# Scores of the two heads staggered by one pass, one exponential for each head, and the feature scores of the last layer regrouped

## The edit

In `scores` the first head's products go one pass ahead of the second's, with a wait on the free bank for each head and a signal for each head. Each tile has two exponentials of 512 columns instead of one of 1024. Counts of `p_ready` and `st_ready` double; readers of both heads wait for both. In the features, all twelve Gelus come first, then all sigmoids, then all copies, with a buffer for each chunk. The softmax of `faw` moves into the experts' block. SyncE asks for the first weights of the third attention before it handles the bias rows, and TensorE starts that attention's projections when its own part of the features is done.

```diff
-                def scores(n, p, k, two):
+                def scores(n, p, k, two, free=None):
...
-                    for m, (kk, qq) in enumerate(((Kh, Qh), (Kh, Ql), (Kl, Qh))):
-                        for h2 in range(2):
-                            mm(ps[:, 2 * two + h2, q0:CH], kk[p][head(h2), keys], qq[p][head(h2), queries], m == 0, False)
-                    for h2 in range(2):
-                        ins = mm(ps[:, 2 * two + h2, q0:CH], auxK[head(h2), keys], auxQ[p][head(h2), queries], False, True)
-                    ins.then_inc(s["st_ready"], 1)
+                    factors = ((Kh[p], Qh[p]), (Kh[p], Ql[p]), (Kl[p], Qh[p]), (auxK, auxQ[p]))
+
+                    def part(m, h2):
+                        kk, qq = factors[m]
+                        return mm(ps[:, 2 * two + h2, q0:CH], kk[head(h2), keys], qq[head(h2), queries], m == 0, m == 3)
+
+                    if free is not None:
+                        pe.wait_ge(s["p_ready"], 2 * free - 1)
+                    part(0, 0)
+                    part(1, 0)
+                    if free is not None:
+                        pe.wait_ge(s["p_ready"], 2 * free)
+                    part(0, 1)
+                    part(2, 0)
+                    part(1, 1)
+                    part(3, 0).then_inc(s["st_ready"], 1)
+                    part(2, 1)
+                    part(3, 1).then_inc(s["st_ready"], 1)
...
-                    pe.wait_ge(s["p_ready"], tiles + 1)
-                    scores(n, p, 2 * g + 1, 0)
-                    pe.wait_ge(s["p_ready"], tiles + 2)
-                    scores(n, p, 2 * g + 1, 1)
+                    scores(n, p, 2 * g + 1, 0, tiles + 1)
+                    scores(n, p, 2 * g + 1, 1, tiles + 2)
...
-                        pe.wait_ge(s["p_ready"], tiles + 3)
+                        pe.wait_ge(s["p_ready"], 2 * (tiles + 3))
                         excess(m, m % 2, u, SCA)
...
-                            act.activation(work[:, 2 * e:2 * e + 2, q0:CH], ps[:, b:b + 2, q0:CH], ACT.Exp,
-                                           scale=L.scale).then_inc(s["p_ready"], 1)
+                            act.activation(work[:, 2 * e, q0:CH], ps[:, b, q0:CH], ACT.Exp, scale=L.scale)\
+                                .then_inc(s["p_ready"], 1)
+                            act.wait_ge(s["st_ready"], 2 * tile + 2)
+                            act.activation(work[:, 2 * e + 1, q0:CH], ps[:, b + 1, q0:CH], ACT.Exp, scale=L.scale)\
+                                .then_inc(s["p_ready"], 1)
...
+                pe.wait_ge(fw_ready, 1)
+                pe.transpose(ps[0:NF, 7, 0:HEADS], faw[:, 0:NF], ident[0:HEADS, 0:HEADS]).then_inc(fwT_psum, 1)
+                pe.wait_ge(fw_ready, 2)
+                for c in range(NC):
+                    pe.wait_ge(ft_ready, 3 * c + 3)
                     for m in range(3):
                         M = P if m < 2 else FH
-                        mm = pe.matmul(ps[0:NF, 3, :], w2b[0:M, m, :], work[0:M, m, :], start=(m == 0), stop=(m == 2))
-                    mm.then_inc(ft_psum, 1)
...
+                        mm = pe.matmul(ps[0:NF, (6 + c) % 8, :], w2b[0:M, m, :], fh[c][m][0:M, :], start=(m == 0), stop=(m == 2))
+                    mm.then_inc(fo_psum, 1)
+                for c in range(NC):
+                    pe.wait_ge(fs_ready, c + 1)
+                    pe.matmul(ps[0:HEADS, 4 + c, :], fawT[:], fs[c], start=True, stop=True).then_inc(br_psum, 1)
```

More of the change, by code:

```diff
@@ L344, in program @@
         small = over[:].rearrange("p m (n t e) -> p (m n) t e", t=NT, e=E_EXP)
-        brow, fs = acc[0:HEADS, 0, 0, :], acc[0:NF, 0, 1, :]
-        bparts = acc[0:HEADS, 1, 0, :].bitcast(BF16).rearrange("h (m q) -> h m q", m=2)
+        fh = [[work[:, slot if slot < 8 else slot + NC, :] for slot in range(3 * c, 3 * c + 3)] for c in range(NC)]
+        fs = [acc[0:NF, c // 2, c % 2, :] for c in range(NC)]
+        brow = [(over if c < 2 else oT)[0:HEADS, c % 2, :] for c in range(NC)]
+        bparts = [acc[0:HEADS, c // 2, c % 2, :].bitcast(BF16).rearrange("h (m q) -> h m q", m=2) for c in range(NC)]
         bT = [wm[0:2 * TPC, p, :].rearrange("r (c q) -> r c q", q=P) for p in range(2)]
@@ L434, in program @@
                              "br_ready", "br_out"))
-        bp_ready = sem("bp_ready")
+        bp_ready, fo_psum, fs_ready = sem("bp_ready"), sem("fo_psum"), sem("fs_ready")
         block = ctx.enter_context(nc.Block())
@@ L469, in _, with bias_rows @@
             sp.wait_ge(consts_ready, 1)
+            def bias_rows():
+                sp.wait_ge(F[0]["f_psum"], NC)
+                sp.dma_start(work[:, 8:8 + NC, :].rearrange("p c q -> p (c q)"), a["c_aux"]).then_inc(aux_in, 16)
+                for c in range(NC):
+                    sp.wait_ge(br_ready, c + 1)
+                    sp.dma_start(brow_dram[:, c * CH:(c + 1) * CH], brow[c]).then_inc(br_out, 16)
+                    sp.wait_ge(bp_ready, 2 * c + 2)
+                    sp.dma_start(bparts_dram[:, :, c * CH:(c + 1) * CH], bparts[c]).then_inc(br_out, 16)
+                sp.wait_ge(br_out, 32 * NC)
+                sp.wait_ge(aux_ready, 1)
             def attention(L):
@@ L525, in cycle @@
                     if L.main(x) and g == 1 and n + 1 < PAIRS and L.featured:
-                        at_least(sp, s["st_ready"], 2 * K * n)
+                        at_least(sp, s["st_ready"], 2 * (2 * K * n))
                         load_bias(n + 1, 1 - n % 2)
@@ L540, in opening @@
                     if L.featured:
+                        bias_rows()
                         load_bias(0, 0)
@@ L557, in _ @@
             sp.wait_ge(A[1]["x_added"], NC * PAIRS)
[L558 to L566, removed]
             attention(LAYERS[2])
@@ L698, in values @@
                         at_least(pe, s["o_ready"], NC * n + c)
-                    pe.wait_ge(s["p_ready"], 2 * K * n + 2 * k + 2)
+                    pe.wait_ge(s["p_ready"], 2 * (2 * K * n + 2 * k + 2))
                     if tiles[1][2]:
@@ L725, in row_block @@
                         pe.wait_ge(s["mrow_done"], 64 * (NC * n + c + 1))
-                    at_least(pe, s["p_ready"], tiles - 1)
+                    at_least(pe, s["p_ready"], 2 * (tiles - 1))
                     for sl, m, u in L.units_in(x - 1):
@@ L730, in row_block @@
                     scores(n, p, 2 * g, 0)
-                    at_least(pe, s["p_ready"], tiles)
+                    at_least(pe, s["p_ready"], 2 * (tiles))
                     for b in SLOT_BANK[1:]:
@@ L766, in jobs @@
                                 if sl and L.main(x):
-                                    pe.wait_ge(s["p_ready"], 4 * x + 4)
+                                    pe.wait_ge(s["p_ready"], 2 * (4 * x + 4))
                                 if job_at[b] is not None:
@@ L819, in closing @@
                     ins.then_inc(s["den_psum"], 1)
-                    pe.wait_ge(s["p_ready"], 2 * K * PAIRS)
+                    pe.wait_ge(s["p_ready"], 2 * (2 * K * PAIRS))
                     pe.wait_ge(s["o_ready"], NC * PAIRS)
@@ L959, in features @@
             def features():
-                pe.wait_ge(fw_ready, 1)
-                pe.transpose(ps[0:NF, 7, 0:HEADS], faw[:, 0:NF], ident[0:HEADS, 0:HEADS]).then_inc(fwT_psum, 1)
                 pe.wait_ge(yt_ready, 7 * NC)
@@ L966, in features @@
                         M = P if m < 2 else FH
-                        if c >= 1:
-                            pe.wait_ge(ft_ready, 4 * (c - 1) + m + 1)
-                        pe.matmul(ps[0:M, m, :], wext[:, m * P:m * P + M], yv[:, c * CH:(c + 1) * CH],
+                        at_least(pe, ft_ready, 3 * c + m - 5)
+                        pe.matmul(ps[0:M, (3 * c + m) % 6, :], wext[:, m * P:m * P + M], yv[:, c * CH:(c + 1) * CH],
                                   start=True, stop=True).then_inc(ft_psum, 1)
-                    pe.wait_ge(ft_ready, 4 * c + 3)
+                pe.wait_ge(fw_ready, 1)
[3 more added lines that the diff above has]
+                    pe.wait_ge(ft_ready, 3 * c + 3)
                     for m in range(3):
                         M = P if m < 2 else FH
-                        mm = pe.matmul(ps[0:NF, 3, :], w2b[0:M, m, :], work[0:M, m, :], start=(m == 0), stop=(m == 2))
-                    mm.then_inc(ft_psum, 1)
[L976 to L980, removed]
+                        mm = pe.matmul(ps[0:NF, (6 + c) % 8, :], w2b[0:M, m, :], fh[c][m][0:M, :], start=(m == 0), stop=(m == 2))
+                    mm.then_inc(fo_psum, 1)
+                for c in range(NC):
+                    pe.wait_ge(fs_ready, c + 1)
+                    pe.matmul(ps[0:HEADS, 4 + c, :], fawT[:], fs[c], start=True, stop=True).then_inc(br_psum, 1)
             pe.wait_ge(ident_in, 16)
@@ L1077, in cycle @@
                             e = tile % RING
-                            act.wait_ge(s["st_ready"], tile + 1)
+                            act.wait_ge(s["st_ready"], 2 * tile + 1)
                             if tile >= RING:
@@ L1116, in _ @@
```

(30 more changed lines are left out.)

## The computation

```python
# layers 0, 1, 3: attention of 16 heads of 64 over 2048 rows
dot = einsum('bhid,bhjd->bhij', q, k) * scale
att = softmax(where(mask, dot, -inf) + bias)
x = x + concat_heads(att @ v) @ w_o + b_o
...
# the bias of layer 3
hmid = gelu(einsum('bnd,fdk->bfnk', x, ext_w1) + ext_b1, approximate=False)   # 5 features of 64
feature_scores = sigmoid(einsum('bfnk,fk->bfn', hmid, ext_w2) + ext_b2)
fw = softmax(faw, axis=-1)                                                    # 16 heads x 5
bias = einsum('bnf,hf->bhn', feature_scores, fw)
...
# layer 0's feed-forward block: 8 experts, top 1, with a capacity
```

## Where the time went without the edit

| Read from | Value |
|---|---|
| time, median of three | 3821.25 us |
| time of the profiled execution | 3822.36 us |
| its span in the profile | 3820.6 us |
| TensorE, VectorE, ScalarE busy | 3613.8, 2863.1, 2268.2 us |
| share of the chain that ended last: TensorE, VectorE, ScalarE | 86%, 6%, 3% |
| exponential of 1024 columns (128x1024), mean | 1027 ns, 1248 of them |
| copy of 512 columns from PSUM to V by ScalarE, mean | 598 ns |
| second product of the features, one chunk (L974) | 2.83 us |
| third product of the features, one chunk (L980) | 1.03 us |
| first product, second chunk (L969) | 2.99 us |
| one table load of ScalarE among the features | 1.28 us |

### Its profile

The page is one execution under the profiler, slowest core; times in us unless marked ns, Lnnn a source line. Parts: engine busy times, 40 slices in busy tenths (PEclk is TensorE's granted clock), DMA queues, the critical chain, the costliest instruction groups (busy, mean ns, idle before and its releaser), DMA issues.

```text
span 3820.6 us, 65042 instructions
## 1 busy us (share of the span) xinstructions
PE 3613.8 (95%) x24697; PEld 1864.0 (49%) x24697; DVE 2863.1 (75%) x5691; ACT 2268.2 (59%) x2644; POOL 451.4 (12%) x486
## 2 busy tenths in 40 slices
PE   5999999999999977999999997799999999999999
PEld 3445444444444433555555555244545444454545
DVE  6878878778777776777777776487777878778775
ACT  4666666666666514666666652566666666666664
POOL 2000000000000002332323221000000000000000
PEclk9999999999999988999999997799999999999999
DMA  1000000000000000000000000000000000000000
GB/s 48 8 9 10 10 9 10 9 10 10 7 10 7 15 5 4 15 16 13 16 16 11 13 15 2 22 5 11 8 9 10 10 9 11 9 8 11 7 10 15
DMA packets 43631, 43.05 MB, mean 11 GB/s; under 512 B 16210, under 2 KB 30298, under 8 KB 43066
## 3 DMA queue, kind: packets, MB, share of 16 engines
q1 hardware_dynamic: 43322, 38.88, 3.4%
HBM read 36.38 MB, written 1.69 MB: 10 GB/s over the span
## 4 chain that ended last, share of the span: by engine, by line
PE 86%; DVE 6%; ACT 3%; issue 2%; SPq 1%; DMA 1%; POOL 1%; DVEq 0%; POOLq 0%
PE ps L592 82%; ACT work L1084 1%; DVE x L1557 1%; PE ps L929 1%; DVE over L1379 1%; PE ps L940 1%; SPq L499 1%; DMA auxQ<-mrow 1%; DVE wexp L1379 1%; PE ps L969 0%; DVE V L1287 0%; ACT Kh L1044 0%; DVE stats L1275 0%; ACT wexp L1099 0%; ACT over L1099 0%
## 5 line engine op out<-in xcount | busy, mean ns | idle before, releaser
L1356 DVE TENSOR_TENSOR acc<-acc,work 128x1024 f32<-128x1024 f32 (+2 forms) x1152 | 1386.4, 1203 | 62.0 <-ACT work L1084 18.0
L1084 ACT ACTIVATE work<-ps 128x1024 f32<-128x1024 f32 (+1 forms) x1344 | 1276.1, 996 | 201.2 <-PE ps L592 191.6
L592 PE MATMUL ps<-work,V 128*64 128x512 f32 (+3 forms) x5376 | 1233.1, 579 | 0.0
L1379 DVE CUSTOM_DVE_ANT_0 over<-ps,over,mpart 128x512 f32<-128x512 f32 (+3 forms) x642 | 423.3, 697 | 506.8 <-PE ps L592 499.9
L592 PEld LDWEIGHTS ps<-work,V 128*64 128x64 f32 x5376 | 448.9, 137 | 539.7 <-issue 444.5
L592 PE MATMUL ps<-Qh,Kh 64*128 64x512 f32 (+3 forms) x2688 | 659.0, 485 | 36.9 <-ACT work L1084 10.2
L1069 ACT ACTIVATE over<-ps 128x1024 f32<-128x1024 f32 (+1 forms) x321 | 315.9, 984 | 571.5 <-PE ps L592 571.5
L592 PE MATMUL ps<-Qh,Kl 64*128 64x512 f32 (+3 forms) x2688 | 526.8, 386 | 0.0
L592 PE MATMUL ps<-Ql,Kh 64*128 64x512 f32 (+3 forms) x2688 | 523.8, 384 | 0.0
L592 PE MATMUL ps<-auxQ,auxK 64*128 64x512 bf16 (+3 forms) x2688 | 519.7, 380 | 0.0
L1379 DVE CUSTOM_DVE_ANT_0 wexp<-ps,wexp 128x512 f32<-128x512 f32 (+1 forms) x632 | 377.0, 635 | 41.9 <-POOL wexp L1207 16.2
(11 more groups left out here) (190 smaller groups left out, 2749.6 us busy)
## 6 DMA issues: line engine op xcount, KB each, us to landing
rden<-inverse_sums SPq DMA_DIRECT2D x186, 128.0 KB, 2.9
auxQ<-mrow SPq DMA_DIRECT2D x384, 1.0 KB
wqk<-in_wqk SPq DMA_DIRECT2D x24, 128.0 KB, 2.5
dcomp<-rden SPq DMA_DIRECT2D x186, 2.0 KB
wv<-in_wv SPq DMA_DIRECT2D x24, 64.0 KB, 2.2
inverse_sums<-rcomp SPq DMA_DIRECT2D x93, 4.0 KB, 1.3
work<-in_mlp_w SPq DMA_DIRECT2D x1, 1024.0 KB
work<-in_c_aux SPq DMA_DIRECT2D x1, 1024.0 KB, 4.8
```

Source lines behind the costliest of these rows:

```text
L592: return pe.matmul(o, w, m, start=start, stop=stop, skip_group_check=True)
L1084: act.activation(work[:, 2 * e:2 * e + 2, q0:CH], ps[:, b:b + 2, q0:CH], ACT.Exp, scale=L.scale).then_inc(s["p_ready"], 1)
L1356: dve.tensor_tensor(o, o, work[:, slots[two]:slots[two] + 2, q0:CH], ALU.add).then_inc(s["acc_ready"], 1)
L1379: dve.tensor_tensor_reduce(clipped[:, h2, col:col + w], ps[:, b0 + h2, col:col + w], clipped[:, h2, col:col + w], 1.0, start, ALU.add, ALU ...
```

## Forecast, written ahead of the run

TensorE, busy 95% of the span, was taken to bound the attentions. About 65 us from the scores and 18 from the features, together 83 us, gave 3738 us, range 3690 to 3805.

## Measured

Run time went down by 1.1%.

The changed kernel takes 3777.9 us (median of four, 3777.26 to 3779.03), against 3820.95 us for the kernel before on the same chip: a ratio of 0.9888, 95% interval 0.9871 to 0.9905. It is 43 us faster; 83 us had been forecast.

The account below looks back on a forecast made before the run.

Parts of the forecast that it names:

- The features: Regrouped features between second and third attention: projections start near 2426 instead of 2444.5, saving 18 us.
- The cost of the half exponentials: ScalarE in the scores: a 512-column exponential should last about 590 ns and follow at about 0.49 us.
- The way to a slower kernel: Scores: 512-column exponentials follow only at full 0.6 us, excess pass 0.3 us later each round, about 3900 us; slower 0.09.
- The scores' term: Score rounds of the attentions: 0.2 us a round net, over 336 rounds about 65 us saved.
- The third tile's wait of 0.28 us goes: TensorE, third tile: first head can start 0.4 us earlier, second is wanted one pass later, so the 0.28 us wait goes.
- The stagger leaves one pass half empty each round, 0.23 us: TensorE in the scores: first head's products one pass ahead leave one pass half empty, costing 0.23 us a round.
- The excess wait shrinks: TensorE, excess pass behind the fourth tile: its wait for ScalarE, put at 0.25 us, shrinks.
- the prediction's own net of 0.2 us a round: Scores: third tile's wait gone and excess wait smaller, against the stagger's 0.23 us, gives 0.2 us saved a round.
- Multiplying one round of the first attention by all 336: Scores, all attentions: the net 0.2 us a round taken over 336 rounds, about 65 us.

## Afterwards

### Why the prediction was right about the direction and forecast twice the gain

**The cause of the gain.** The 43 us are two effects of about equal size. With the features alone regrouped the kernel took 3800.6 us, 21 us less than before. The rest, 22 us, comes from the scores, and needs both halves of that edit: with only the exponentials split the kernel was 36 us slower than with the features alone, with only the products reordered it was 7 us slower or equal. Together they let the third tile's first head start 0.24 us early (by the median of the first attention), and its exponentials follow early. Before, both heads' excess pass behind the fourth tile waited for an exponential, about 0.125 us a round longer than the base pass ahead of it takes. Now the second head's follows its base pass at once, only the first head's waits, beside it, and the work behind the pass starts 0.13 us earlier in the round (median of the first attention).

**The features were sized right.** The prediction counted 14 us for the first products, 11.3 for the second and 4.1 for the third, and 18 us saved in all. The trace after shows 14.23, 11.12 and 3.68 us, and the run with the features alone gained 21 us. One table load after the last norm and one before the sigmoids are left of the eight, 1.28 us each. (The Trainium skill, "ScalarE: Activation LUTs", section "What ACT_TABLE_LOAD costs", gives about 1.28 us for the load, and about 2.66 with the drain that it counts beside it; the trace has the 1.28, and the load starts 0.02 us behind the copy before it, so no drain shows here.)

**The cost of the half exponentials was right.** The prediction worked out about 590 ns for 512 columns, and 0.49 us from one to the next. Measured are 603 and 607 ns (means of each head's), 0.47 to 0.50 us apart where one follows another at once:

```profile
L1103 ACT ACTIVATE work<-ps 128x512 f32<-128x512 f32 x1248 | 757.7, 607 | 0.0
L1100 ACT ACTIVATE work<-ps 128x512 f32<-128x512 f32 x1248 | 753.0, 603 | 90.4 <-PE ps L599 85.5
```

The way to a slower kernel, exponentials that follow each other only after their full 0.6 us, did not come.

**The scores' term was mis-sized: 65 us were forecast, 22 came.** Rounds became 0.12, 0.03 and 0.09 us shorter in the three attentions, against the features alone, where 0.2 was forecast for each. This table is worked out from the traces, from the first tile's last product in an attention's first round to the same product in its last round, us:

| | first (128 rounds) | second, causal (80) | third (128) |
|---|---|---|---|
| before | 1268.6 | 793.8 | 1286.4 |
| features alone | 1269.1 | 793.4 | 1285.4 |
| changed | 1254.0 | 791.3 | 1273.8 |
| exponentials split alone | 1282.2 | 798.7 | 1297.8 |
| order of the products alone | 1270.4 | 794.2 | 1286.9 |
| changed, one exponential a round shorter | 1246.0 | 787.1 | 1265.0 |

Against the features alone, the changed kernel's three stretches are 28.8 us shorter together, and the rest of its trace is 4.3 us longer. The granted clock is 1.00 in the three attentions in both traces, so the clock isn't what made them shorter. Between the attentions and behind the last it is 0.78, 0.80 and 0.93 in the changed kernel, and 0.78, 0.82 and 0.96 with the features alone; whether that is what took the 4.3 us isn't shown.

Three steps of that term failed, and partly cancelled:

- *The third tile's wait of 0.28 us goes.* This is the main one. The wait went for the first head only. The prediction took the second head to be wanted one pass later, because the program puts it there. But in the first tile of a round both heads start within 3 ns of each other, at 801.38, although another product of the first head stands between them in the program; in this trace only a wait sets them apart. So the second head of the third tile was ready at the same time as the first, and its bank was not: its exponential is the second of the two, and ends about 1.09 us after the first began (802.56 to 803.65), no earlier than the whole exponential did. Its second product starts 2.37 us after the first tile's, where it was 2.32 before (medians of the first attention). The wait of 0.28 us in the round read before became one of 0.35 in the round read after; by the medians it was 0.23 and became 0.29.
- *The stagger leaves one pass half empty each round, 0.23 us.* It leaves next to none, for the same reason: with only the order changed the kernel took 3807.9 us, not the 3880 that this cost would have made, and the three stretches of the table grew by 3.6 us, 0.01 us a round.
- *The excess wait shrinks* (taken as 0.25 us before). Before, both heads' pass started 0.585 us after the start of the fourth tile's last product, and the second head's now starts 0.46 us after it: the wait was about 0.125 us. Some 0.1 us more is saved behind it, where the next work follows the second head's pass after 0.32 us instead of 0.43. So the price was near, but the late second head takes most of it back. By the medians of the first attention the excess pass's first head starts 0.19 us earlier within the round, its second head 0.02, and the work behind it 0.13.

That the term still came out as a gain is in part luck. With the third tile's wait left in place, the prediction's own net of 0.2 us a round, less 0.28, would have been a loss; the pass that it took to be lost, and was not, made up for it.

That the second head holds the round was tried by shortening just the exponential it waits for, by half of its columns: the head started 0.21 us earlier, and the kernel took 3751.2 us, 27 us less, 21 of them in the three stretches. The 50 to 65 us expected of it did not come. The next exponential came only 0.05 us earlier, since it then waited for the second tile's own products, and the fourth tile's second head, which waits for the row of exponentials too, started 0.06 us earlier. So TensorE's pace there is set by ScalarE's row of exponentials, and TensorE's own first two tiles stand 0.05 us behind it.

**The causal attention gained almost nothing**, 2.1 us over its 80 rounds. Multiplying one round of the first attention by all 336 counted them in. The excess's weight loads in the stretch of the second attention (1500 to 2300 us), before:

```profile
L592 PEld LDWEIGHTS ps<-Kd,Qh 64*128 64x128 f32 x440 | 35.8, 185 | 58.5 <-DVE mpart L1379 28.7 <-issue 22.6 <-ACT work L1084 5.7
```

and after (1490 to 2290 us):

```profile
L599 PEld LDWEIGHTS ps<-Kd,Qh 64*128 64x128 f32 x436 | 38.2, 184 | 51.5 <-DVE mpart L1395 28.1 <-issue 22.7
```

The row joins two excess passes of a round. The one behind the fourth tile left the weight loads idle for an exponential in only 23 of the 80 rounds, where it did in 121 of the 128 of the first attention; that is the 5.7 us, and they are gone. The 28 us that VectorE ended are another pass's, the one that opens a round, and they stayed. In 16 of the 23 rounds the next round opens with that wait for VectorE, and those 16 became 0.15 us shorter in all, against the features alone; the other seven became 0.13 us shorter each. But in the first attention 20 rounds are followed by such a wait too, and they became 0.13 us shorter all the same. That VectorE swallowed the gain of the 16 is thus not shown; no run tried it.

### What to carry to other kernels

Where two halves of an engine work side by side, an order in the program need not set a distance between them (here 3 ns); find out from the starts in the trace which of the two is ready when, before counting on one being wanted later. When a buffer is handed back in two parts, price the later part: the consumer that needs it gains nothing unless it truly comes later. Read a wait in each stage before multiplying it over all of them. And where two halves work side by side, idle time that is gone from a view need not be a wait that is gone: compare starts.

### What the runs showed of the hardware

Two products over 64 rows each, in the two halves of TensorE's array, start here as their own operands and banks allow: the second head's first product started 3 ns after the first head's, ahead of a product that comes before it in the program, and the first head's second product started 0.23 us later. (The Trainium skill, "TensorEngine Tiling (Array Packing)", section "Key Properties", says that tiles operate independently and load and multiply in parallel; the starts here agree, 3 ns apart.) Where a wait came between, the halves ran 0.35 us apart in the third tile of the round shown, and 0.40 in its fourth.

ScalarE's exponentials of 512 columns last about 0.60 us and start 0.47 to 0.50 us apart, one of 256 columns lasts 0.38 us by the median and 0.40 in the round shown. How soon another could follow a 256-column one isn't shown, since the next one waited for its scores.
